# A graph network kernel: part of the adjacency build moved into the first attention, and one source row of thirteen picked by TensorE in the second

### What is the reference?

```python
x = _layernorm(x + _L0_gnn_ref(x, src, dst, ...))   # attention, 8 heads, + feed-forward
x = _layernorm(x + _L1_gnn_ref(edge_index, x))      # sum: out = segment_sum(norm * x[row], col)
x = _layernorm(x + _L2_gnn_ref(x, ntype, ...))      # attention, 4 heads, typed linear maps
x = _layernorm(x + _L3_gnn_ref(x, edge_index, ...)) # sum again, then two linear maps

# _L1_gnn_ref
deg = segment_sum(ones_like(row), row)              # out-degree
norm = rsqrt(deg)[row] * rsqrt(deg)[col]
# _L2_gnn_ref
e = leaky_relu(h_l[src] + h_r[dst], 0.2)
alpha = softmax of e over the edges of one dst
msg = h[src] * alpha
agg = segment_sum(msg, dst)
```

### What does the change do?

- The planes are computed inside groups 2 to 11 of the first attention, 256 steps at a time, and 62 of the 148 adjacency batches inside groups 13 to 49; these use one PSUM bank (6), buffers that lie in X and hT, and column numbers in PSUM. X is loaded again afterwards. The histogram is gone: the out-degree is the sum of the stored adjacency, by one product with the identity per half batch.
- The adjacency lies in HBM in pieces of 32 steps, 3200 contiguous bytes to a partition.
- The rows of a sum are scattered by GpSimd, chunk by chunk, to the node they end (or to a spare row), and two plain loads replace the 25 gathers.
- In the second attention GpSimd gathers 12 of the 13 rows. For the thirteenth ScalarE makes a one-hot over all 3200 nodes (25 Squares and one Relu, from a row of source numbers fetched for each step), TensorE multiplies it with the node rows, which stay in SBUF (25 fp32 products), and ScalarE copies the result into the gathered buffer. The typed tiles no longer share two output buffers.

```diff
...
+    GATHERED = J - 1
...
+    SIDE = [0 if g < PLANES_AT + PLANES + 1 or g in (LABELS_AT + 5, JOINS_AT + 3) or g >= GROUPS - 2 else 1 if g < NT + 2 and g % 2 else 2 for g in range(GROUPS)]
+    SIDE_BEFORE = [sum(SIDE[:g]) for g in range(GROUPS + 1)]
+    EARLY = SIDE_BEFORE[GROUPS]
+    if EARLY % 2:
+        SIDE[GROUPS - 3] -= 1
+        SIDE_BEFORE = [sum(SIDE[:g]) for g in range(GROUPS + 1)]
+        EARLY -= 1
...
+    SUM_BLOCKS = [[(n * CH // PAIR + q * 128, min(128, ASTEPS - n * CH // PAIR - q * 128), d) for q in range(max(1, min(CH, ACOLS - n * CH) // 256)) for d in range(PAIR)]
+                  for n in range(NCH)]
...
-        adj_d = dram("adj_d", [NCH - 1, 128, NT, CH], BF16)
-        adj_last_d = dram("adj_last_d", [128, NT, LASTCH], BF16)
-        sums_d = [dram(f"sums{k}_d", [ACOLS, D]) for k in range(2)]
+        PCOLS = PAIR * PIECE
+        adj_d = dram("adj_d", [PIECES, 128, NT * PCOLS], BF16)
+        src_rows_d = dram("src_rows_d", [ESTEPS + 6, 128])
+        sums_d = [dram(f"sums{k}_d", [PAD + PAIR * SBLK * 128, D]) for k in range(2)]
...
+        past = part.take([EBLK, PLANE + 2], BF16)
...
+        src_hot_a = [part.take([AK // 2, 128, 2], BF16) for b in range(2)]
+        staged_a = [part.take([NT, PCOLS], BF16), Zone(hT_both).take([NT, PCOLS], BF16)]
...
-        node_row, node_col0 = ps[7][:, 0:128], ps[7][:, 128:256]
...
+        node_col0, node_row, step_row = ps[7][:, 0:128], ps[7][:, 1:129], ps[7][:, 0:PLANE + 2]
...
+        def unit_of(i):
+
+            n, half = divmod(i, 2)
+            hots_of = (src_hot_a, col_hot_a) if n < EARLY else (src_hot_b, col_hot_b)
+            staged = (staged_a if n < EARLY else staged_b)[i * PER_BANK // PIECE % 2]
+            at = i * PER_BANK % PIECE * PAIR
+            bank = ps[6] if n < EARLY else ps[(0, 1, 2, 4)[i % 4]]
+            return n, half, hots_of[0][n % 2], hots_of[1][n % 2], staged[:, :, at:at + PAIR * PER_BANK], bank
...
+        src_row = [part.take([128]) for b in range(2)]
+        chosen_by = [part.take([NT, 128]) for b in range(2)]
+        minus_node = part.take([NT])
+        H_rows = part.take([NT, HXW])
+        chosen_in = (ps[1][:, 0:D + H2], ps[2][:, 0:D + H2])
...
+            def piece_stored(p):
+
+                sp.wait_ge(AS["evicted"], (p + 1) * PIECE // PER_BANK)
+                sp.dma_start(adj_d[p], view((staged_a if p < EARLY * AK // PIECE else staged_b)[p % 2], "p t c -> p (t c)")).then_inc(AS[f"stored{p % 2}"], 16)
...
+                for p in range(SIDE_BEFORE[g] * AK // PIECE, SIDE_BEFORE[g + 1] * AK // PIECE):
+                    piece_stored(p)
+
+            sp.wait_ge(AS["stored0"], 16 * ((EARLY * AK // PIECE + 1) // 2))
+            sp.wait_ge(AS["padded"], 1)
+            sp.dma_start(X[:, 0:NT - 1, :], view(a["x"][0:(NT - 1) * 128, :], "(t p) d -> p t d", p=128)).then_inc(x_loaded, 16)
...
+                for b in range(2):
+                    sp.wait_ge(S[f"rows_stored{b}"], 16 * (k + 1) * CHUNK_BLOCKS[NCH - 2 + b])
+                for half, part in enumerate(halves):
+                    sp.dma_start(summed[:, part[0]:part[-1] + 1, :],
+                                 view(sums_d[k][part[0] * 128:(part[-1] + 1) * 128, :], "(t p) d -> p t d", p=128)).then_inc(S[f"final_landed{half}"], 16)
...
             def sums_of(k):
                 S = SS
-                for b in range(2):
-                    pool.wait_ge(S[f"rows_stored{b}"], 16 * ((NCH + 1 - b) // 2) * (k + 1))
-                for t in range(NT):
-                    nc.gpsimd.indirect_dma_start(out=summed[:, t, :], out_offset=None, in_=sums_d[k],
-                                                 in_offset=bass.IndirectOffsetOnAxis(ap=last_sum_i[:, t:t + 1], axis=0)).then_inc(S[f"final_landed{int(t in halves[1])}"], 16)
+                for n in range(NCH):
+                    pool.wait_ge(S["copied"], k * NCH + n + 1)
+                    for q, (s0, w, d) in enumerate(SUM_BLOCKS[n]):
+                        nc.gpsimd.indirect_dma_start(out=sums_d[k], out_offset=bass.IndirectOffsetOnAxis(ap=sum_to_i[0:w, d, s0 // 128:s0 // 128 + 1], axis=0),
...
-                        for j in range(J):
+                        for j in range(GATHERED):
                             nc.gpsimd.indirect_dma_start(out=gathered[b][:, j * w:(j + 1) * w], out_offset=None, in_=table,
                                                          in_offset=bass.IndirectOffsetOnAxis(ap=index_cols[b][:, j:j + 1], axis=0)).then_inc(S[f"landed{b}"], 16)
...
+            def counts_kept(i):
+
+                n, half, _, _, kept, bank = unit_of(i)
+                p = i * PER_BANK // PIECE
+                act.wait_ge(AS["counted"], i + 1)
+                if i * PER_BANK % PIECE == 0 and p >= 2:
+                    act.wait_ge(AS[f"stored{p % 2}"], 16 * (p // 2))
+                nc.scalar.copy(view(kept, "p h (j d) -> p h j d", d=PAIR),
+                               view(bank[:, 0:PER_BANK * HID], "p (j h d) -> p h j d", h=NT, d=PAIR)).then_inc(AS["evicted"], 1)
...
+            def row_of(step, b):
+
+                nc.scalar.dma_start(src_row[b], view(src_rows_d[bass.ds(step, 1), :], "o e -> (o e)").partition_broadcast(128)).then_inc(S[f"row{b}"], 16)
+
+            def choose(step, b, use):
+                act.wait_ge(S[f"row{b}"], 16 * (use + 1))
+                for t in range(NT):
+                    last = nc.scalar.activation(chosen_by[b][:, t, :], src_row[b], ACT.Square, bias=minus_node[:, t:t + 1])
+                last.then_inc(S["apart"], 1)
+                act.wait_ge(S["apart"], use * 2 + b + 1)
+                row_of(step + 2, b)
+                flat = view(chosen_by[b], "p t e -> p (t e)")
+                nc.scalar.activation(flat, flat, ACT.Relu, bias=ones[:, 0:1], scale=-1.0).then_inc(S["chosen"], 1)
+
+            def put(b, use):
+                act.wait_ge(S["product"], use * 2 + b + 1)
+                act.wait_ge(S[f"free{b}"], use + 1)
+                nc.scalar.copy(gathered[b][:, GATHERED * (D + H2):], chosen_in[b]).then_inc(S["put"], 1)
+
+            act.wait_ge(LS["rows_kept"], 32)
+            act.wait_ge(S["ready0"], 1)
+            for b in range(2):
+                row_of(b, b)
+            for b in range(2):
+                choose(b, b, 0)
+            put(0, 0)
             for b in range(2):
                 nc.scalar.copy(index_cols[b], src_lanes[:, b * J:(b + 1) * J]).then_inc(S[f"index{b}"], 1)
 
             def pair(it):
                 for b in range(2):
-                    act.wait_ge(S[f"landed{b}"], (it + 1) * (16 * J))
+                    act.wait_ge(S[f"landed{b}"], (it + 1) * (16 * GATHERED))
                     nc.scalar.copy(index_cols[b], src_lanes[:, bass.ds(it * (2 * J) + (b + 2) * J, J)]).then_inc(S[f"index{b}"], 1)
                     act.wait_ge(S["diffs"], it * 2 + b + 1)
                     nc.scalar.activation(expd, diff, ACT.Exp).then_inc(S["exps"], 1)
+                    choose(it * 2 + b + 2, b, it + 1)
+                    put(1 - b, it + b)
...
-            def degrees(n):
-                pe.wait_ge(FS["hist"], n + 1)
-                for j in range(HK):
-                    mm = nc.tensor.matmul(ps[3][:, 0:NT], lo_hot[n % 2][:, :, j], hi_hot[n % 2][:, :, j], start=False, stop=False)
-                mm.then_inc(FS["hist_used"], 1)
+            def steps_of(q):
+
+                c0, w = PLANE_COLS[q]
+                pe.wait_ge(AS["past"], q + 1)
+                if q:
+                    pe.wait_ge(AS["act_read"], q)
+                    pe.wait_ge(AS["dve_read"], q)
+                for out_of, terms in ((ps[6][:, 0:w], ((planes[0], 2),)), (ps[3][:, PLANE:PLANE + w], ((planes[1], 2),)),
+                                      (ps[3][:, 0:w], ((pair_plane, 2), (planes[3], 2))),
+                                      (ps[6][:, PLANE:PLANE + w], ((signs[:, 0:1, :], 2), (signs[:, 1:2, :], 1)))):
+                    for m, (plane, shift) in enumerate(terms):
+                        for c in range(EBLK):
+                            mm = nc.tensor.matmul(out_of, plane[:, min(c, plane.shape[1] - 1), :], past[:, c, shift:shift + w],
+                                                  start=(m == 0 and c == 0), stop=(m == len(terms) - 1 and c == EBLK - 1))
+                mm.then_inc(AS["stepped"], 1)
...
+            def degrees(upto, first, last):
+
+                while n_degrees[0] < upto:
+                    i = n_degrees[0]
+                    mm = nc.tensor.matmul(view(ps[3][:, 0:PER_BANK * HID], "p (h c) -> p h c", h=NT), ident_b[:, :], unit_of(i)[4], start=(i == first), stop=(i == last))
+                    n_degrees[0] += 1
+                    if i == last:
+                        mm.then_inc(AS["degrees"], 1)
+
+            def bank_read(g):
+
+                if PLANES_AT <= g < PLANES_AT + PLANES:
+                    pe.wait_ge(AS["act_read"], g - PLANES_AT + 1)
+                if SIDE_BEFORE[g + 1]:
```

(165 more changed lines are left out.)

349 lines of the change are left out of this document (173 added, 176 removed).

### Where does the old version spend its time?

The page is one execution under the profiler, slowest core; times in us unless marked ns, Lnnn a source line. Parts: engine busy times, 40 slices in busy tenths (PEclk is TensorE's granted clock), DMA queues, the critical chain, the costliest instruction groups (busy, mean ns, idle before and its releaser), DMA issues.

```text
span 3315.7 us, 34455 instructions
## 1 busy us (share of the span) xinstructions
PE 1366.7 (41%) x10277; PEld 1061.6 (32%) x10309; DVE 2162.1 (65%) x4909; ACT 678.8 (20%) x1482; POOL 1711.6 (52%) x1798
## 2 busy tenths in 40 slices
PE   2677766666566526465569350000000000000892
PEld 1466666665455526344434130000000000000442
DVE  2499899966666638689940376676767667676104
ACT  1343333334343313135510010000000000000001
POOL 0577777777777650000000257777777777763002
PEclk7777777767777758765579785555555555555996
DMA  3666665555555520024455123333333333332541
GB/s 93 204 186 190 188 196 186 191 186 186 183 186 188 181 69 1 0 61 133 127 206 213 46 55 109 109 109 108 108 109 109 111 117 109 109 104 59 222 166 43
DMA packets 232238, 435.65 MB, mean 131 GB/s; under 512 B 61143, under 2 KB 159318, under 8 KB 229670
## 3 DMA queue, kind: packets, MB, share of 16 engines
q1 hardware_dynamic: 160688, 260.78, 22.0%
q0 software_dynamic: 70144, 171.26, 20.0%
q10 hardware_dynamic: 1270, 1.80, 0.2%
HBM read 271.17 MB, written 162.52 MB: 131 GB/s over the span
## 4 chain that ended last, share of the span: by engine, by line
PE 31%; POOL 23%; DVE 22%; issue 15%; DMA 5%; SPq 2%; ACT 1%; DVEq 0%; POOLq 0%; ACTq 0%
POOL zone L692 17%; PE ps L1157 9%; PE ps L976 8%; PE ps L1037 7%; DVE zone L1736 5%; DMA zone<-h_d,zone 4%; POOL zone L654 3%; DVE zone L1737 2%; DVE zone L1462 2%; DVE zone L1842 2%; PE ps L988 2%; POOL zone L679 1%; PE ps L1130 1%; DVE zone L1459 1%; PE ps L1001 1%
## 5 line engine op out<-in xcount | busy, mean ns | idle before, releaser
L654 POOL DMA_INDIRECT zone<-kv_d,T_ends x830 | 791.5, 954 | 354.2 <-issue 247.5
L692 POOL DMA_INDIRECT zone<-h_d,zone x806 | 764.9, 949 | 246.5 <-issue 236.6
L679 POOL DMA_INDIRECT zone<-sums_d,last_sum_i x50 | 48.9, 979 | 746.8 <-DMA sums_d<-hn 732.2
L1186 PE MATMUL ps<-ident,zone 128*4 128x128 f32 x1 | 0.4, 375 | 1032.8 <-DVE zone L1859 1032.8
L976 PE MATMUL ps<-R,zone 128*128 x1664 | 300.0, 355 | 209.5 <-issue 190.1
L976 PEld LDWEIGHTS ps<-R,zone 128*128 128x128 f32 x1664 | 281.2, 263 | 221.7 <-issue 221.7
L1157 PE MATMUL ps<-zone 128*128 128x512 bf16 (+1 forms) x1472 | 303.3, 365 | 95.7 <-DVE zone L1750 94.4
L1186 PEld LDWEIGHTS ps<-ident,zone 128*4 128x4 f32 x1 | 0.1, 82 | 1033.0 <-DVE zone L1859 1033.0
L1037 PE MATMUL ps<-zone 128*128 128x136 f32 x1664 | 274.6, 322 | 47.2 <-issue 43.9
L1037 PEld LDWEIGHTS ps<-zone 128*128 128x128 f32 x1664 | 246.5, 222 | 75.7 <-issue 60.6
L1847 DVE TENSOR_TENSOR ps<-zone,ps 128x132 f32<-128x132 f32 x806 | 241.0, 299 | 27.5
(11 more groups left out here) (436 smaller groups left out, 2615.2 us busy)
## 6 DMA issues: line engine op xcount, KB each, us to landing
zone<-adj_d SPq DMA_DIRECT2D x18, 3200.0 KB, 10.6
parts_d<-zone SPq DMA_DIRECT2D x104, 544.0 KB
state_att<-zone SPq DMA_DIRECT2D x62, 884.0 KB, 3.8
adj_d<-zone SPq DMA_DIRECT2D x18, 1600.0 KB, 7.3
zone<-labels_d SPq DMA_DIRECT2D x52, 512.0 KB, 6.8
zone<-kv_d,T_ends POOLq DMA_INDIRECT x830
zone<-h_d,zone POOLq DMA_INDIRECT x806, 2.6
kv_d<-zone SPq DMA_DIRECT2D x25, 128.0 KB, 1.7
```

The source lines that it names most:

```text
L654: nc.gpsimd.indirect_dma_start(out=ring_slots[:, h % RING, at, :], out_offset=None, in_=kv_d, in_offset=bass.IndirectOffsetOnAxis(ap=edge_ ...
L692: nc.gpsimd.indirect_dma_start(out=gathered[b][:, j * w:(j + 1) * w], out_offset=None, in_=table, in_offset=bass.IndirectOffsetOnAxis(ap=i ...
```

### How long did it take before?

| | us |
|---|---|
| median of 3 runs (lowest to highest) | 3319.64 (3314.7 to 3325.94) |
| the profiled execution, its span | 3317.47, 3315.7 |
| busy in the span: PE, DVE, ACT, POOL | 1366.7, 2162.1, 678.8, 1711.6 |
| DVE L1736 / L1737, the one-hots of an adjacency batch, x148 each | 180.9 / 84.7 |
| ACT L780 and L782, Square and Relu over 128x1024, mean of one | 1.156, 1.149 |
| PE L1157, the products of both sums, x1472 | 303.3 |

### Faster or slower?

The kernel now needs 2.5% less time.

The changed kernel takes 3240.39 us (median of 4 runs, 3235.33 to 3242.64) against 3322.79 us before on the same chip: a ratio of 0.9752, 95% interval 0.9726 to 0.9777. It is faster by about 82 us, where 238 us were forecast; 3240 us lies above the range.

What follows compares the result with a forecast made beforehand. GpSimd's gathers were taken to pace the first attention, 20.1 us a group, and all issue to fill the second's gather steps. 53 + 102 + 48 + 72 + 12 - 25 - 24 = 238 us off 3319.6; predicted 3085 us, between 3035 and 3165.

Steps and rivals of the forecast that it cites:

- 25 us for the side work: First attention: 62 adjacency batches of about 3.2 us replace 56 histogram batches; charged about 25 us more.
- a way to the other side: Strongest case against: low clock in second attention plus handed bank, time near 3350 us; slower given 0.04.
- the handed bank: First attention: the bank passed between TensorE and ScalarE adds 3 us to 37 groups, 111 us.
- a choosing at the low clock: Second attention: ScalarE or TensorE takes 18 us a step instead of 16.25, 110 us more rather than 72 less.
- 53 us for taking them out of the later stage: Behind the feed-forward part: planes go from 1380.15 to 1435.4 us, about 53 us less.
- The adjacency stage: Planes and adjacency, to the first sum's table: 53 us for planes and 102 for 62 fewer batches, 155 us less.
- The second attention: Its 62 steps: one gather fewer is 1.25 us a step, 77 us; fits narrowly, so 72 us less.
- the 15.0: Second attention: the 15.0 us remaining in a step, of which VectorE needs about 13 and ScalarE about 14.
- the 11: Second attention: ScalarE's 25 squares and one Relu over 3,200 columns, about 11 us a step.
- The typed tiles: Ahead of second attention: tiles no longer wait for their stores, 12 us won.
- ScalarE's two choices: Starting the second attention: two choices up front and one behind the last step, about 24 us more.
- The sums: Both sums: scatters behind each chunk and one load replace 25 gathers, leaving some 17 us; twice 24, 48 us less.

### Why the prediction missed the size

**The main cause.** The change came out 82 us faster instead of 238 because the first attention grew by 164 us, which ate all of the 152 us saved in the adjacency stage; the prediction had charged 25 us for it. Most of it is the side work in the loop: 62 of the 148 adjacency batches, made there early. With TensorE's products and ScalarE's evictions of these batches left out, the kernel took 3154.8 us instead of 3240.4; with VectorE's one-hots for them left out as well, 3109.0 us, and groups 14 to 51 were back at 20.1 us. VectorE's one-hots left out alone gave 3237.2 us, no gain. In the run without any of them the first attention was still 37 us longer than before, 33 of these in the ten groups that compute the planes.

**The step that failed: 25 us for the side work.** The prediction said that GpSimd's gathers pace the groups at 20.1 us and that VectorE, busy 0.91, stays near 0.95, and it charged 25 us for the side work, 0.7 us in each of 37 groups. The gathers did pace the kernel before: GpSimd waited 4.0 us for TensorE in 750 us. But the prediction went by how busy the engines were and not by how long the list is that TensorE must work through in order. Before, TensorE was busy 0.57 of the time between 780 and 905 us, but the parts of its list wait for other engines: 3.8 us of "issue", 3.8 us of expanding, the turning back, the sums, and VectorE's products and reductions between two groups. With all side work of the early batches left out, this ring of waits took 20.6 us from the sums of one group to those of the next, as long as 16 gathers of 1.25 us, so it had next to no room. Four half batches with four hand-overs of one bank put 5.1 us between the expanding and the sums, where 1.9 us had been, and the groups of the changed kernel went from 20.0 to 23.4 us, 131 us over groups 14 to 51. VectorE was busy 0.77 of the window in the changed kernel, not 0.95: the ring left it waiting. How the loss divides between TensorE's products, ScalarE's evictions and the waits between them is not shown, as they were left out together.

The prediction had named this as a way to the other side, 3 us more in 37 groups by the handed bank, 111 us; that half of it came. The other half, a choosing at the low clock in the second attention, did not: the granted clock was 0.73 there.

The Trainium skill, Perfetto Trace Analysis, section Identifying the Most-Contended Engine, says to find the engine with the highest occupancy and to optimize that one first. By that rule VectorE was the one here (0.77 of 780 to 905 us in the changed kernel, GpSimd 0.64, TensorE's weight loads 0.54), and the measurement differs: 60 x 3.26 = 196 us of work taken from it alone gave 3 us, within the spread of the runs. The Trainium skill, Perfetto Trace Analysis, section Matmuls, says that independent groups of products should rotate through PSUM banks, so that the eviction of one runs beside the products of the next. The one run on it goes the same way: two banks in turn, with all but the last of the early out-degree products left out, gave 3197.7 us, 43 us less; that run doesn't tell the banks from the products.

**A second limit behind the first.** The prediction had VectorE near 0.95 but not limiting. Once the part of TensorE and ScalarE is gone, VectorE's two pairs of one-hots (3.2 and 3.0 us in the chain) hold the group at 21.2 us in the mean, and that costs the 46 us between 3154.8 and 3109.0. Neither engine's work is free; removed alone, only the longer of the two gives time back.

**The planes were not free either.** The prediction counted 53 us for taking them out of the later stage, and nothing for putting them in: groups 3 to 12 went from 20.0 to 23.4 us, 34 us in all. Their products (4.7 us) stand in TensorE's list, and VectorE waits for them and then works about 6 us before it turns to the products of the next group. With the products made twice, these ten groups took 45.5 us more, in a single run: nothing there absorbs TensorE's work.

**Late raising** was not in the prediction. Turning the maxima back ahead of the first counts, and raising them ahead of ScalarE's first evictions, gave 3213.1 us, 27 us less, so the order explains about a sixth of the 164 us.

**The adjacency stage** was right: 155 us forecast, 152.3 measured.

**The second attention** was right in its sum and off in its terms. The 62 steps were forecast to give 72 us; from the first gather to the second sum's table they gave 81.6 us (1095.8 to 1014.2), a step being 12 gathers of 1.25 us. ScalarE was forecast at about 14 us of the 15.0 and fits: in most steps the next landing comes 1.4 to 1.9 us after it is done, and it waits another 1.8 to 1.9 us for VectorE. Its squares and the Relu took 7.4 + 3.0 = 10.4 us where the prediction had 11; the row that the prediction named, 1.15 us for 1,024 columns, gives only 7.2 us for their 6,400 columns, so the 11 held an allowance for 25 short instructions that no row of it showed. ScalarE in one step of the loop, and GpSimd's first gather of the stage:

```profile
2882.67 0.20 ACT L973 COPY zone<-src_lanes 128x13 int32 x1 [1.47 <-DMA zone<-h_d,zone]
2884.72 0.26 ACT L975 ACTIVATE ps<-zone 128x104 f32<-128x104 f32 x1 [1.85 <-DVE zone L2046]
2884.92 7.40 ACT L948 ACTIVATE zone<-zone 128x128 f32<-128x128 f32 x25
2892.87 2.96 ACT L953 ACTIVATE zone<-zone,ones 128x3200 f32<-128x3200 f32 x1 [0.55 <-ACT zone L948]
```
```profile
1982.06 0.96 POOL L745 DMA_INDIRECT zone<-h_d,zone  x1 [26.69 <-ACT zone L968]
```

The typed tiles were to give 12 us and gave 1 (55.6 to 54.5 us): the stores they no longer wait for had not been what held them. The first gather waits 26.7 us for ScalarE's two choices and the load of their rows, and comes 84.6 us after the norm instead of 60.0. With all thirteen rows gathered again the kernel took 3295.8 us, so this part of the change is worth 55 us net.

**The sums** gave 18 and 17 us instead of 24 each. In the second, from the last product to the last landing, 38.4 us became 15.7, close to the forecast (41 to 17). But the gathers had brought the first half of the nodes earlier than the second, and VectorE worked on it meanwhile; both halves now land together, and the stretch from there to the end grew from 46.5 to 50.7 us.

### What carries over to other kernels?

Before work is moved beside a loop, write down the longest ring through each engine's in-order list, waits included, and compare it with the loop's period; an engine that is idle for 40% of it can still have no room. Count a product that must be evicted before the next one as the product, the eviction and both waits, and give such work a second bank. When the removal of one engine's work changes nothing, remove the others' and then both, since two limits can lie close behind each other, here 23.4 and 21.2 us.

### What was not expected of the hardware?

- Beside a ScalarE and a TensorE that are busy 533 and 393 of 730 us, a gather of GpSimd takes 944 ns with 0.30 us between two, as it did when they were busy 21 and 0 us (946 ns).
- The 25 Squares over 128 columns are listed at 387 ns each, but 25 of them take 7.40 us, 296 ns each: neighbours overlap, and the mean of one overstates what a row of them costs. The Trainium skill, ScalarE: Activation LUTs, section What ACT_TABLE_LOAD costs, states 280 ns and 0.833 ns a column for an activation whose bias is one value for each partition, and about 93 ns of overlap between neighbours, 387 and 294 ns here; the trace agrees.
- The granted clock between 2150 and 2880 us was 0.73 with TensorE busy 393 us there, and 0.50 before with TensorE idle; the second sum's chunks behind it took the same 16.6 us as before.
